# First attention layer of a four-layer graph network: part of the subtraction "exponential less its rounded copy" written by GpSimd instead of VectorE

### Which function is being tuned?

```python
def _L0_gnn_ref(x, spatial_encoding, edge_encoding, Wq, bq, Wk, bk, Wv, bv):
    q = x @ Wq.T + bq
    k = x @ Wk.T + bk
    v = x @ Wv.T + bv
    a = q @ k.T * scale + spatial_encoding + edge_encoding
    attn = softmax(a, axis=-1)
    return attn @ v

h = maximum(_layernorm(x), 0.0)
x = x + _L0_gnn_ref(h, adj, adj, ...)      # the layer of the change
x = x + _L1_gnn_ref(...)                   # then three more layers
x = x + _L2_gnn_ref(...)                   # its deg = sum(adj != 0, axis=0) and row counts
x = x + _L3_gnn_ref(...)                   #   are collected while the first layer runs
```

### Which lines change?

Of the 33 tiles of `p_lo` in the first layer, the five n = 3, 7, 11, 15, 19 are written by GpSimd and the other 28 by VectorE. GpSimd's subtraction stands in its program behind the issue of the count of block 3, 5, 7 and 9, and for n = 19 behind the issue of block 10. The five signal a semaphore of their own, and who waited for `plo` now waits for the one that belongs to the tile (`rest_done`). The instruction itself and its operands are the same.

```diff
+POOL_REST = [3, 7, 11, 15, 19]
+REST0 = 3 * 11 - len(POOL_REST)
...
+        def rest_done(eng, n):
+
+            if n in POOL_REST:
+                eng.wait_ge(plo_pool, POOL_REST.index(n) + 1)
+            else:
+                eng.wait_ge(plo, n + 1 - sum(k < n for k in POOL_REST))
...
+            def weights_rest(n):
+
+                pool.wait_ge(pf[0], n + 1)
+                wait(pool, agg[0], n - 2)
+                pool.tensor_tensor(own(p_lo, n), slot(n)[0:rows(n % NB), :], f(own(p_hi, n)),
+                                   ALU.subtract).then_inc(plo_pool, 1)
+
             for k in range(NB - 1):
                 count(k)
+                if 2 * k - 3 in POOL_REST:
+                    weights_rest(2 * k - 3)
             norm(1, 0)
             count(NB - 1)
+            weights_rest(19)
             norm(1, 1)
...
-                wait(dve, plo, n - SLOTS + 1)
+                if n >= SLOTS:
+                    rest_done(dve, n - SLOTS)
...
             def weights_lo(n):
+
+                if n in POOL_REST:
+                    return
 
                 dve.wait_ge(pf[0], n + 1)
                 wait(dve, agg[0], n - 2)
...
-                                  lambda: pe.wait_ge(plo, n + 1)).then_inc(agg[0], 1)
+                                  lambda: rest_done(pe, n)).then_inc(agg[0], 1)
...
-                    weighted(n, B0.sums, (p_hi, p_lo), (v_hi, v_lo), W, lambda: pe.wait_ge(plo, n + 1),
+                    weighted(n, B0.sums, (p_hi, p_lo), (v_hi, v_lo), W, lambda: rest_done(pe, n),
                              x_add[0]).then_inc(agg[0], 1)
```

More of the change, by code:

```diff
@@ L321, in graph_layers_kernel @@
         phi, pf, plo, agg = sem("phi"), sems("pf", 2), sem("plo"), sems("agg", 2)
+        plo_pool = sem("plo_pool")
         bv_add, rinv_set = sem("bv_add"), sems("rinv_set", 2)
@@ L683, in lay_left @@
                 act.wait_ge(left_mm, gi + 1)
-                act.wait_ge(plo, 2 * SLOTS + gi + 1)
+                rest_done(act, 2 * SLOTS + gi)
                 bank = item_bank("left", gi)
@@ L923, in w_hi @@
                 act.activation(ring(p_lo, n), full3(n), ACT.Copy).then_inc(phi, 1)
-                act.wait_ge(plo, NT + n)
+                act.wait_ge(plo, REST0 + n)
                 act.activation(ps[0:rows(n % NB), COPY_BANK, 0:CW[n // NB]], full3(n)[0:rows(n % NB), :], ACT.Copy).then_inc(
@@ L1245, in mask @@
                 if n == 0:
-                    dve.wait_ge(plo, NT)
+                    rest_done(dve, NT - 1)
                 dve.tensor_scalar(sum1(n), adj_tile(n), 0.0, FAR, ALU.is_equal, ALU.mult).then_inc(masked, 1)
@@ L2066, in aggregate3 @@
                     add_up(2)
-                pe.wait_ge(plo, NT + n + 1)
+                pe.wait_ge(plo, REST0 + n + 1)
                 if twice:
```

### What did one profiled run look like?

How to read it: one execution, slowest core, us unless ns; L and a number is a source line. 1 busy time by engine, 2 the same in 40 slices (tenths; PEclk the granted TensorE clock), 3 DMA queues, 4 the chain that set the end, 5 groups by cost and what they waited for, 6 DMA issues and landing times.

```text
span 387.1 us, 7538 instructions
## 1 busy us (share of the span) xinstructions
PE 372.5 (96%) x2519; PEld 342.6 (88%) x2519; DVE 342.5 (88%) x775; ACT 255.6 (66%) x528; POOL 130.4 (34%) x142
## 2 busy tenths in 40 slices
PE   7999999999999999999999989999999999989894
PEld 6888889989989999999899978898888898989783
DVE  5899899899896697999999879989987998898894
ACT  2553599989788566798779797223432566467883
POOL 2273021101210142333222010025100399479882
PEclk9999999999999999999999999999999999999999
DMA  7996034334100001100000000000000000010011
GB/s 239 366 382 213 9 86 84 61 68 73 22 3 0 2 2 37 45 1 2 3 0 2 0 3 0 2 1 2 0 2 0 1 17 3 0 56 2 2 54 37
DMA packets 12409, 18.16 MB, mean 47 GB/s; under 512 B 944, under 2 KB 8010, under 8 KB 12372
## 3 DMA queue, kind: packets, MB, share of 16 engines
q1 hardware_dynamic: 10356, 13.50, 10.2%
q0 software_dynamic: 1472, 3.67, 5.1%
q10 hardware_dynamic: 544, 0.52, 0.4%
HBM read 12.10 MB, written 1.39 MB: 35 GB/s over the span
## 4 chain that ended last, share of the span: by engine, by line
PE 64%; DVE 12%; issue 10%; POOL 7%; ACT 5%; DVEq 0%; POOLq 0%; ACTq 0%
PE ps L363 9%; PE ps L364 8%; PE ps L365 8%; PE ps L1744 7%; PE ps L1739 7%; PE ps L1740 6%; PE ps L1657 4%; PE ps L1999 3%; PE ps L2000 3%; POOL raw_a L562 3%; DVE p_lo L1262 2%; POOL raw_b L562 2%; PE ps L1614 2%; DVE s_sb L1247 2%; ACT p_lo L923 1%
## 5 line engine op out<-in xcount | busy, mean ns | idle before, releaser
L1739 PE MATMUL ps<-v_hi,p_hi 128*128 128x258 f32 (+2 forms) x223 | 59.3, 296 | 1.5 <-DVE x_sb L1079 0.7
L1740 PE MATMUL ps<-v_lo,p_hi 128*128 128x258 f32 (+2 forms) x223 | 56.3, 282 | 0.0
L1739 PEld LDWEIGHTS ps<-v_hi,p_hi 128*128 128x128 f32 (+2 forms) x223 | 41.1, 184 | 3.4 <-ACT p_hi L636 0.9
L450 POOL TENSOR_TENSOR mr_all<-mr_all,mhalf 128x4 f32<-128x4 f32 (+1 forms) x12 | 13.5, 1128 | 83.9 <-DVE mr_all L974 83.9
L1740 PEld LDWEIGHTS ps<-v_lo,p_hi 128*128 128x128 f32 (+2 forms) x223 | 41.2, 185 | 0.5
L1061 DVE TENSOR_TENSOR s_sb<-s_sb,ps 128x512 f32<-128x512 f32 (+3 forms) x63 | 38.4, 610 | 0.8 <-PE ps L1726 0.7
L507 POOL TENSOR_TENSOR mid_lo<-adjT_sb,mid_hi 128x512 fp32r<-128x512 f32 (+2 forms) x16 | 21.6, 1347 | 50.5 <-ACT mid_hi L762 50.5
L1744 PE MATMUL ps<-v_hi,p_lo 128*128 128x258 f32 (+2 forms) x223 | 37.0, 284 | 0.9 <-DVE p_lo L1262 0.8
L1744 PEld LDWEIGHTS ps<-v_hi,p_lo 128*128 128x128 f32 (+2 forms) x223 | 29.9, 185 | 1.7 <-DVE p_lo L1262 1.3
L1739 PE MATMUL ps<-big_hi,mid_hi 128*128 128x258 f32 (+1 forms) x110 | 29.2, 297 | 0.4 <-ACT s_sb L785 0.3
L2062 PE MATMUL ps<-big_hi,p_lo 128*128 128x256 f32 (+1 forms) x110 | 28.3, 288 | 0.3 <-ACT p_lo L923 0.3
(11 more groups left out here) (282 smaller groups left out, 1222.4 us busy)
## 6 DMA issues: line engine op xcount, KB each, us to landing
adjT_sb<-in_adjT_dram SPq DMA_DIRECT2D x1, 2816.0 KB, 16.5
adjT_sb<-in_adjT_dram SPq DMA_DIRECT2D x3, 768.0 KB, 10.7
adjT_sb<-in_adjT_dram SPq DMA_DIRECT2D x1, 1815.0 KB, 21.5
counts<-nz POOLq DMA_DIRECT2D x5, 338.5 KB, 3.7
counts<-nz_more POOLq DMA_DIRECT2D x5, 338.5 KB, 3.7
out_dram<-x_sb SPq DMA_DIRECT2D x10, 128.0 KB
x_sb<-in_x_dram SPq DMA_DIRECT2D x2, 256.0 KB, 3.7
x_sb<-in_x_dram SPq DMA_DIRECT2D x1, 512.0 KB, 3.9
```

The source lines that it names most:

```text
L1739: pe.matmul(out_ap, left_[0][0:k, n % RING, mine], right_[0][0:k, j, 0:cols_], start=(j == 0), stop=False)
L1740: pe.matmul(out_ap, left_[0][0:k, n % RING, mine], right_[1][0:k, j, 0:cols_], start=False, stop=False)
```

### How long did it take before?

| | us |
|---|---|
| median of 3 runs | 389.29 (388.73 to 389.29) |
| the profiled execution, its own time | 389.22 |
| span of its trace | 387.1 |

### What was expected?

The prediction took TensorE to bound the first layer. Its terms, +1.4 (tile 3), +0.3 (tile 7), +1.2 (tiles 11 to 19), +0.3 (stretched VectorE work), -0.6 (end of the group), sum to +2.6 us: 391.9 us, range 389.7 to 393.8.

### Did it help?

The kernel now needs 1.3% more time.

| | median us | ratio to before (95% interval) |
|---|---|---|
| kernel before | 389.26 | |
| with the change | 393.88 (393.80 to 394.68) | 1.0126 (1.0114 to 1.0138) |

The change made the kernel 4.6 us slower, which is 2.0 us more than the forecast of 391.9 and just above its range. The span of the profiled execution went from 387.1 to 391.9 us, and TensorE's clock was granted in full (1.00) in every stretch of the first layer from 50 to 110 us.

The account below looks back on a forecast made before the run.

Parts of the forecast that it names:

- tile 3: First layer: GpSimd's tile ready at 63.0 to 63.6 us, TensorE wants it at 61.92; +1.4 us.
- the mechanism: First layer: GpSimd's subtractions stand behind counts that wait for ScalarE; TensorE waits and, without idle time, the whole pipeline moves.
- strongest other way: Lighter VectorE lets ScalarE run ahead, counts and five tiles come in time, gap at 82 us closes: about 388.6 us; faster 0.12.
- the gain: End of first group: VectorE no longer does tile 11's subtraction ahead of the output additions that free the accumulators; -0.6 us.
- the term for tiles 11 to 19: +1.2 us: tile 15 0.9 to 1.5 us too late, partly covered; tiles 11 and 19 about in time.
- the covering: At tile 15: part of its lateness of 0.9 to 1.5 us is covered by earlier delays.
- the prediction's 0.3 for tile 7: First layer, tile 7: GpSimd's tile comes about in time, late by a few tenths; +0.3 us.
- 0.3 us for VectorE's instructions that GpSimd stretches: First layer: VectorE's work takes longer beside GpSimd's subtraction, as in the second layer (1.70 us instead of 0.68); +0.3 us.

### Why the prediction had the direction right and the size wrong

**The main cause.** The change made the kernel 4.6 us slower (389.3 to 393.9) because GpSimd handed its tiles of the remainder to TensorE too late. GpSimd works in program order, and each subtraction stood behind the issue of a count DMA, which waits for a sum of ScalarE's and then takes 0.86 us. With nothing changed but the subtraction standing ahead of that issue, the kernel took 388.26 us, 0.22% less than the kernel before (389.06 beside it); in that run no engine waited for GpSimd's tiles. In the changed kernel TensorE, the engine that sets the pace of this layer (10.00 of 10 us busy before in four of six stretches), waited for them four times, 3.9 us in all. With tile 3 or tile 15 alone on GpSimd the kernel lost 1.35 and 1.37 us while VectorE stood still beside the subtraction, so that nothing of VectorE's could be stretched.

**Right: the mechanism, and tile 3.** The prediction took the end of the count's issue (61.85 us) as the earliest start of tile 3 and the moment TensorE wants it (61.92) as the deadline, and said +1.4 us. TensorE fell behind by 1.40 us there, and with tile 3 alone on GpSimd the kernel took 390.41 us, 1.35 more than before. That the whole pipeline moves where its pacing engine has no idle time was right as well: TensorE's idle gap of 0.68 us further on swallowed none of it. The prediction's strongest other way, that a lighter VectorE lets ScalarE and so the counts come earlier, did not happen: block 3's count was issued at 60.95 us, before the change at 60.99.

**Right: the gain.** VectorE's subtraction of tile 11 stood ahead of the output additions that free TensorE's accumulators. -0.6 us was predicted; TensorE went from 2.03 us behind to 1.46 there. The same gain shows in the kernel with the subtraction ahead of the count, whose first matmul of tile 11 starts at 81.68 instead of 82.25 us.

**Wrong: the term for tiles 11 to 19.** The prediction put it at +1.2 us, with tiles 11 and 19 "about in time" and tile 15's lateness of 0.9 to 1.5 us partly covered by the earlier delays. In the changed kernel TensorE lost 3.6 us from the start of tile 11 on (1.46 behind at its first matmul, 5.04 after tile 19): 1.4 for tile 11, 1.6 for tile 15, 0.6 around tile 19. The step that failed is the covering. It supposes that GpSimd stays on its old timetable while TensorE falls behind; but the count is released by ScalarE, ScalarE's exponentials wait for VectorE's scores, and those for TensorE. The counts moved along: that of block 5 was issued 1.5 us later than before (72.30 against 70.80), that of block 7 2.5 (84.21 against 81.68), that of block 9 3.05 (95.16 against 92.11), while TensorE was 1.4, 1.5 to 2.0, and 2.8 us behind. None came less late than TensorE was. Before and after:

```profile
70.80 0.85 POOL L484 DMA_DIRECT2D counts<-nz_more  x1 [4.33 <-ACT nz_more L656]
81.68 0.85 POOL L484 DMA_DIRECT2D counts<-nz_more  x1 [4.93 <-ACT nz_more L656]
```
```profile
72.30 0.85 POOL L494 DMA_DIRECT2D counts<-nz_more  x1 [4.11 <-ACT nz_more L676]
```

With tile 15 alone on GpSimd the kernel took 390.54 us, +1.37, where tile 15 cost 1.6 behind three late tiles: the earlier delays covered nothing. For tile 11 the estimate compared the arrival (83.6 to 84.2) with where TensorE took the tile up before (83.68), not with where it would be after the gain of 0.6: the gain ahead of a deadline brings the deadline forward. With tile 11 alone the kernel took 389.57 us, +0.40: 0.67 us of waiting against the gap won.

**The sum.** The three tiles run alone cost 1.35 + 0.40 + 1.37 = 3.1 us. Tiles 7 and 19 were not run alone; in the trace of the changed kernel TensorE lost 0.6 us at the one and 0.6 around the other, which is more than the prediction's 0.3 for tile 7. That makes 4.3 of the 4.6 us, and tile 11's wait was 0.4 us longer in company (1.11 against 0.67). The trace shows a way for that, though no run isolates it: VectorE's wait for tile 7's score buffer, which the prediction left out. VectorE took up the next tile of scores 2.65 us later than before (74.61 against 71.96), ScalarE's exponential behind it came 2.58 later (75.74 against 73.16), and block 7's count 2.53, while TensorE was only 2.03 behind and then regained 0.6. VectorE's row in the changed kernel:

```profile
74.61 0.50 DVE L1033 TENSOR_TENSOR s_sb<-ps,adjT_sb 128x330 f32<-128x330 f32 x1 [1.67 <-POOL p_lo L500]
```

**Small in this kernel: the hold-up of VectorE.** The prediction allowed 0.3 us for VectorE's instructions that GpSimd stretches. The largest in the changed kernel was the running maximum beside tile 11:

```profile
84.65 2.08 DVE L1074 TENSOR_TENSOR m_sb<-m_sb,s_sb 128x330 f32<-128x330 f32 x1
```

It took 2.08 us instead of 0.49 (beside tile 19 a short one took 0.41 instead of 0.17), and ended 0.37 us after GpSimd's subtraction (86.36); TensorE was waiting for that same subtraction until then. With tile 11 alone on GpSimd the same maximum took 1.63 us, and nothing of that showed in the time beyond the lateness. During tiles 3, 7 and 15 VectorE was standing still anyway, at the buffer of the scores: 6.3 us, its longest waits. With tile 3 alone on GpSimd and a buffer of its own for the scores that had to wait, VectorE's wait of 2.50 us was gone and the time unchanged (390.59 against 390.41 us). For tile 3, then, VectorE's wait was longer than TensorE's and yet not the one through which the delay came in; for tiles 7 and 15 this was not tried. The 0.3 us allowed for stretching was hardly spent, and tile 7 cost 0.3 more than its term: that these two misses cancel is luck.

### What carries over to other kernels?

When work goes to another engine, write down three times for each piece: when its input is ready, when the engine gets to it in its program order, and when the consumer wants it. Here the input was ready at 59.4, the deadline was 61.8, the work took 1.3 us, and a wait and a DMA issue ahead of it in the queue turned a fit into a loss; put the time-critical piece first. A gain ahead of a deadline brings the deadline forward too. And don't let one delay pay for another before asking what releases the late engine: if its releasers hang on the delayed pipeline, it is late again by the same amount.

### What did the runs show of the hardware?

**GpSimd's and VectorE's subtractions of the same tile.** 1.29 us on GpSimd (median of five, in the kernel with the subtraction ahead of the count), 0.60 from start to start on VectorE: a factor of 2.1 (1.9 against the 0.68 us that the record gives VectorE's). The Trainium skill, GPSIMD Engine Reference, section 3.1, gives about 2 for an elementwise operation with two inputs; the trace agrees. The prediction had taken 1.1 to 1.7 us from the second layer. Behind a count's issue the record says 1.59, but it then begins while the issue is still being recorded (61.51, issue until 61.81): from the end of the issue it is 1.29 again.

**Which instructions of VectorE GpSimd holds up.** With five extra subtractions of GpSimd that nobody waited for, and all else as before the change, the kernel took 393.42 us, +4.4, almost what the change itself lost, by another way. VectorE's running maxima (both inputs in SBUF) took 1.98, 1.99 and 2.29 us instead of 0.69 and 0.49 beside them. With the five real subtractions ahead of the counts, the longest stretched one was 1.22 us instead of 0.68, and while GpSimd did tile 11 VectorE ran the following in the time they take without it (0.68, 0.17 and 1.66 before the change):

```profile
80.24 0.68 DVE L1082 TENSOR_TENSOR s_sb<-s_sb,ps 128x512 f32<-128x512 f32 x1
80.84 0.18 DVE L1099 RECIPROCAL rinv<-ps 128x4 f32<-128x4 f32 x1
81.05 1.66 DVE L1103 SCALAR_TENSOR_TENSOR x_sb<-ps,rinv,x_sb 128x256 f32<-128x256 f32 x4
```

All three read a PSUM operand, and GpSimd's subtraction lay from 80.20 to 81.49 us, over the first two and the start of the third. The held-up ones all have two inputs in SBUF, running maxima and subtractions alike, and they end a fixed time after GpSimd's: 0.36 to 0.37 us with 330 columns, 0.55 to 0.57 with 512, a little less than the 0.49 and 0.69 they take alone. By these figures a held instruction does nearly all its work after GpSimd has ended.

The Trainium skill, SBUF — State Buffer, section "Who interferes with whom", says that a VectorE instruction with two SBUF inputs contends with a GpSimd instruction that reads SBUF, and that with at most one SBUF input, outside the 2-port modes, it does not. The traces agree in both halves. By section "SBUF: two separate sides" of the same page of the Trainium skill, whichever of the two starts first holds the shared ports for its whole instruction and the other waits. The recorded starts don't show this here: among the five extra subtractions the maximum at 102.16 began 0.52 us before GpSimd's record (102.68) and was held until 104.45, while in the changed kernel one that began as much before GpSimd's (105.10) was not held at all:

```profile
104.58 0.50 DVE L1074 TENSOR_TENSOR m_sb<-m_sb,s_sb 126x330 f32<-126x330 f32 x1
```

So the price of a GpSimd subtraction for VectorE lay between nothing and 1.8 us, by what VectorE had in hand at that moment: before moving work to GpSimd, read VectorE's timeline where it will land.

**The clock.** In the run with the extra subtractions TensorE, busy 0.23 of 2 us from 102 to 104 us, was granted 0.58 and 0.56 in the two stretches behind it, most of 4 us at 1.2 instead of 2.4 GHz, and lost 1.5 us there without a wait. In the changed kernel, after waits of up to 1.3 us, the granted clock stayed at 1.00.
